# Aggregating one-hot matrices per head: 64 weight columns, two heads in two column halves of the array, three value parts side by side

### What does this kernel compute?

```python
sim = jax.nn.sigmoid(alpha * sim + beta)
max_v = sim.max(axis=2); max_i = sim.argmax(axis=2)
cat_x = jnp.concatenate([xv, jnp.ones((m * l, 1), y.dtype)], axis=1)
cat_c = jnp.concatenate([cv, jnp.ones((m * s, 1), y.dtype)], axis=1)
agg = cat_c.at[idx].add(mv[:, None] * cat_x)      # the aggregation
agg = agg[:, :-1] / agg[:, -1:]
disp = mv[:, None] * agg[idx]                     # given back to the pixels
out = einsum(disp, Wm) + bm
```

### Which lines change?

The aggregation is done for each head by itself: its 64 columns of `hot` are the weights, and all three parts of its values stand side by side as 99 moving columns. The even head of a pair goes to the partitions 0 to 63 of `a_ps` (column half 0 of the array), the odd one to 64 to 127 (half 1). So 24 matmuls of 128 weight columns and 66 moving columns become 16 of 64 weight columns and 99 moving columns. `AGG`, the width of a pair's sums, goes from 66 to 99, and the two products with `zero` from 264 to 396 columns. The parts are now added after a region is complete: ACT copies all sums in one instruction into `held` (which is now laid over `crs`), POOL adds the three parts in two additions (`total`, laid over `csq`), forms `den` and tells DVE by a new semaphore `s_den`.

```diff
-    AGG = 2 * (CH + 1)
+    PARTS = 3
+    AGG = PARTS * (CH + 1)
...
+        held = crs[:, 0:KT * AGG].rearrange("p (k q c) -> p k q c", k=KT, q=PARTS)
+        total = csq[:, K * P:K * P + KT * (CH + 1)].rearrange("p (k c) -> p k c", k=KT)
...
                 pool.wait_ge(s_tread, upto(R))
-                pool.tensor_tensor(aggf[:, :, :], held[:, :, :], cvd[:, n % 2, r], ALU.add)
+                pool.tensor_tensor(total, held[:, :, 0], held[:, :, 1], ALU.add)
+                pool.drain()
+                pool.tensor_tensor(total, total, held[:, :, 2], ALU.add)
+                pool.drain()
+                pool.tensor_scalar(den[:, :, :], total[:, :, CH:CH + 1], 1.0, None, ALU.add).then_inc(s_den, 1)
+                pool.tensor_tensor(aggf[:, :, :], total[:, :, 0:CH], cvd[:, n % 2, r], ALU.add)
                 pool.drain()
                 pool.wait_ge(s_rec, upto(R))
...
                 act.wait_ge(s_agg, upto(R * GROUPS + GROUPS - 1))
-                for j in range(2):
-                    h = slice(64 * j, 64 * j + 64)
-                    nc.scalar.activation(held[h], a_ps[h, :, j * (CH + 1):j * (CH + 1) + CH], ACT.Copy,
-                                              scale=keep_s[h])
-                for j in range(2):
-                    h, c = slice(64 * j, 64 * j + 64), j * (CH + 1) + CH
-                    op = nc.scalar.activation(den[h], a_ps[h, :, c:c + 1], ACT.Identity, scale=keep_s[h],
-                                              bias=ones[h])
-                op.then_inc(s_tread, 1)
+                nc.scalar.activation(held.rearrange("p k q c -> p (k q c)"),
+                                     a_ps.rearrange("p k c -> p (k c)"), ACT.Copy, scale=keep_s).then_inc(s_tread, 1)
...
-                    dve.wait_ge(s_tread, upto(R))
+                    dve.wait_ge(s_den, upto(R))
                     V.reciprocal(den[:, :, :], den[:, :, :]).then_inc(s_rec, 1)
...
                         for kt in range(KT):
-                            for part in range(3):
-                                op = mm(a_ps[:, kt, :], hot[:, G3 % 2, t, kt * P:(kt + 1) * P],
-                                        vpart[:, part, t, 2 * kt:2 * kt + 2, :].rearrange("p h c -> p (h c)"),
+                            for j in range(2):
+                                h = 2 * kt + j
+                                op = mm(a_ps[64 * j:64 * j + 64, kt].rearrange("p (q c) -> p q c", q=PARTS),
+                                        hot[:, G3 % 2, t, h * CENTRES:(h + 1) * CENTRES], vpart[:, :, t, h, :],
                                         start=False, stop=False, skip_group_check=True)
```

More of the change, by code:

```diff
@@ L138, in cluster_block @@
         tab = sb("tab", [P, 2, 3, KT, 2, CH], BF16)
-        held = sb("held", [P, KT, CH])
         aggf = sb("aggf", [P, KT, CH])
@@ L252, in cluster_block @@
         s_rec = sem("totals_inverted")
+        s_den = sem("totals_counted")
         s_grstdn = sem("image_rstd_refined")
```

### Where does the old version spend its time?

How to read it: one execution, slowest core, us unless ns; L and a number is a source line. 1 busy time by engine, 2 the same in 40 slices (tenths; PEclk the granted TensorE clock), 3 DMA queues, 4 the chain that set the end, 5 groups by cost and what they waited for, 6 DMA issues and landing times.

```text
span 5104.5 us, 154703 instructions
## 1 busy us (share of the span) xinstructions
PE 4784.7 (94%) x59984; PEld 4697.0 (92%) x59984; DVE 4082.1 (80%) x8662; ACT 3687.3 (72%) x8683; POOL 3185.3 (62%) x3423
## 2 busy tenths in 40 slices
PE   1999999999999999999999999999999999999950
PEld 1899999999999999999999999999999999999940
DVE  3788888888888888888888888888888878887730
ACT  4877777777777777777777777777777777767621
POOL 1455665666666676666766666766766667666640
PEclk9999999999999999999999999999999999999975
DMA  5333233455555455554555555554555444444238
GB/s 165 84 88 101 81 90 89 123 140 136 148 148 148 129 148 148 148 144 131 148 147 146 139 138 147 145 147 134 145 147 145 135 111 116 117 115 117 80 104 201
DMA packets 1295754, 665.33 MB, mean 130 GB/s; under 512 B 1105952, under 2 KB 1106352, under 8 KB 1295024
## 3 DMA queue, kind: packets, MB, share of 16 engines
q1 hardware_dynamic: 1295024, 655.43, 47.3%
HBM read 395.15 MB, written 260.05 MB: 128 GB/s over the span
## 4 chain that ended last, share of the span: by engine, by line
PE 91%; DMA 2%; ACT 2%; SPq 2%; issue 1%; DVE 1%; POOL 1%; POOLq 0%; ACTq 0%
PE bank L1013 58%; PE bank L1093 9%; PE bank L1115 7%; PE bank L1176 7%; PE bank L1155 5%; PE bank L1147 4%; SPq L342 1%; DMA chunk<-x 1%; DMA out<-fin 1%; DVE pool L866 0%; ACT ysq L800 0%; PE bank L1041 0%; ACT chunk L650 0%; PE bank L1048 0%; DVE gath L914 0%
## 5 line engine op out<-in xcount | busy, mean ns | idle before, releaser
L616 POOL TENSOR_TENSOR xl<-xr,xh 128x512 fp32r<-128x512 f32 x512 | 653.9, 1277 | 1316.9 <-ACT xh L813 1308.0
L787 ACT ACTIVATE yh<-bank,bpf 128x256 fp32r<-128x256 f32 x1024 | 429.4, 471 | 543.6 <-PE bank L1013 542.3
L909 DVE TENSOR_REDUCE rank<-bank 128x8 f32<-128x512 f32 x1024 | 705.3, 691 | 46.8 <-PE bank L1013 13.8
L631 POOL TENSOR_TENSOR vals<-vals,vpart 128x528 f32<-128x528 f32 x512 | 613.9, 1199 | 144.0 <-ACT vpart L823 142.4
L635 POOL TENSOR_TENSOR dl<-dsq,dh 128x512 fp32r<-128x512 f32 x512 | 661.5, 1292 | 63.5 <-ACT dsq L819 63.5
L925 DVE TENSOR_TENSOR hot<-bank,rank 128x512 bf16<-128x512 f32 x1024 | 652.9, 676 | 0.0
L578 POOL TENSOR_TENSOR vpart<-vals,vpart 128x528 bf16<-128x528 f32 x512 | 616.0, 1203 | 40.5 <-ACT vpart L757 38.8
L1013 PE MATMUL bank<-xh,wph 128*128 128x256 f32 x2048 | 619.0, 302 | 13.4 <-POOL xl L616 13.4
L1013 PE MATMUL bank<-dh,wmh 128*128 128x256 f32 x2048 | 625.1, 305 | 3.6 <-POOL dl L635 3.6
L1013 PE MATMUL bank<-ch,yh 128*128 128x256 f32 x2048 | 622.8, 304 | 0.0
L959 DVE SCALAR_TENSOR_TENSOR yl<-bank,bpf,yh 128x256 fp32r<-128x256 f32 x1024 | 448.1, 479 | 199.7 <-ACT ysq L800 199.6
(11 more groups left out here) (170 smaller groups left out, 14644.9 us busy)
## 6 DMA issues: line engine op xcount, KB each, us to landing
chunk<-x SPq DMA_DIRECT2D x512, 256.0 KB, 3.4
xr<-x SPq DMA_DIRECT2D x1024, 128.0 KB, 3.3
mixed<-xr SPq DMA_DIRECT2D x480, 256.0 KB, 2.0
fin<-mixed SPq DMA_DIRECT2D x480, 256.0 KB, 3.1
out<-fin SPq DMA_DIRECT2D x960, 128.0 KB, 3.0
out<-xr SPq DMA_DIRECT2D x64, 128.0 KB, 2.8
wraw<-wp_t SPq DMA_DIRECT2D x1, 512.0 KB, 4.1
ws<-wm_t SPq DMA_DIRECT2D x1, 256.0 KB, 2.8
```

Of the source, the lines that this page charges most:

```text
L616: pool.tensor_tensor(xl[:, G0 % 2], xr[:, G0 % SLOTS], xh[:, G0 % 2].bitcast(F32), ALU.subtract).then_inc(s_xl, 1)
L631: pool.tensor_tensor(vals[:, G2 % 2], vals[:, G2 % 2], vpart[:, 0], ALU.subtract).then_inc(s_r1, 1)
L787: op = nc.scalar.activation(yh[:, m], y_ps[:, m], ACT.Identity, bias=b[:, m:m + 1])
L909: op = V.tensor_reduce(rank[:, t], sims[t], axis=AX.X, op=ALU.max)
```

### What were the times without the change?

| | us |
|---|---|
| median of 3 runs | 5098.84 (5097.33 to 5101.37) |
| profiled execution, its own time | 5106.24 |
| its span, first to last instruction | 5104.5 |
| PE busy | 4784.7 (94%) |
| DVE / ACT / POOL busy | 4082.1 (80%) / 3687.3 (72%) / 3185.3 (62%) |
| mean granted TensorE clock, of full speed | 0.978 |

### Did it help?

Run time went down by 0.93%.

The changed kernel takes 5052.18 us in the median of 4 runs (5050.67 to 5054.44), the kernel before 5100.1 us beside it: a ratio of 0.9907, 95% interval 0.9889 to 0.9924, 48 us faster. A later comparison on another occasion gave 5052.96 against 5097.06 us, 0.9909 (0.9894 to 0.9924). Forecast were 5036 us and 63 us gained; the sign, the place and the step came out as forecast, and about a quarter of the gain did not arrive.

A forecast was written before the change was run, and what follows sets the result against it. PE bounds: 0.14 us less per step times 493 is 69 us, less 4 (zero products) and 2 (region reads), net 63: profiled 5106.24 to 5043, put at 5036 for the median. Own range 5010 to 5060; 8 in 10, 5010 to 5104.

The forecast's parts named there:

- The bound: Whole kernel: PE bounds, busy 4496 of 4500 us; what an aggregation block gains reaches the time nearly whole, in 493 steps.
- Two halves at once: Aggregation: the two column halves stream side by side in bf16 as in float32 block L1048, 45 ns from pair to pair.
- The switch: Into and out of the halves around each aggregation: emptying the array costs 0.09 us each way, now in every step.
- The weight load: Aggregation: loading 64 bf16 columns costs between 9 and 56 ns, taken as 30, hidden under 45 ns of streaming.
- the fixed 80 of the prediction: Weight loads: a fixed 80 ns part, above which 64 float32 columns cost 56 ns and 128 bf16 columns 17.
- Rival (a): Aggregation: loads set each half's pace at 56 to 60 ns; from 1 us slower to 14 us faster; chance 0.27.
- The sum per step: Aggregation, from last mixing matmul to norms' first load: 0.69 us against 0.83, 0.14 us less per step, 69 us in all.
- The wider products with zero: The 64 products with zero have 132 columns more each, costing 4 us.
- Work beside PE: ACT, POOL and DVE at a region's read: ACT saves some 0.8 us, POOL takes longer; 2 us taken off in all.
- DVE is covered: DVE's inversion starts later, at about 2332.6 instead of 2332.23, but `yl` behind it sits idle 0.47 us for ACT anyway.
- The delay on POOL itself: POOL's work after its additions at a region's read, `xl` first, comes 0.4 to 1 us later.
- The prediction's own bound, 32 times 1 us: Region reads: if the cover for the delay were gone, the loss would be 32 x 1 us = 32 us.

### Why was the prediction right, and where it was short?

The bound: right. PE's chain stayed the end, the step shrank by what the block shrank.

Two halves at once, taken from a float32 block with eight occurrences: right, and shown by sending everything to one half. The switch, 0.09 us each way, read from the same block: right to 0.01 us on the way in; two more of them cost 0.23 us with their small matmul.

The weight load: the value that was chosen, 30 ns, was near, and that was in part luck, as its rows left all from 9 to 56 ns open. In the changed kernel the groups of loads by line and form read, to set beside the earlier trace rows:

```profile
L1178 PEld LDWEIGHTS bank<-vpart,hot 128*64 128x64 bf16 x8192 | 211.6, 109 | 69.2 <-issue 5.9
```

109 ns less the fixed 80 of the prediction are 29 for 64 columns, and with little to stream the pace was 31. Rival (a), by which the load would set 56 ns, did not come about. The trace has 109 ns for a load of 64 columns where 128 took 97, so each column loads more slowly in the halves. The Trainium skill, "TensorEngine Tiling (Array Packing)", section "Restrictions", by which column tiling takes the fast weight load away, agrees with that direction. The size does not agree with "TensorE: Matmul & The Clock Gate" of the Trainium skill, section "LDWEIGHTS (loading the stationary operand)", by whose columns / 1.2 in ns one estimates 53 ns for 64 columns, where 31 ns is an upper bound here.

The sum per step: 0.14 us forecast, 0.134 measured. The wider products with zero: 4 us forecast, 3.5 measured.

The step that failed is "Work beside PE", and in it the sentence that DVE is covered, with 2 us for the whole. The delay on POOL itself was forecast well: 0.4 to 1 us, and its read takes 0.5 us longer. What was wrong is that slack would take it up. The read of the earlier trace rows is one of those that fall two steps ahead of a folding, as one in four does; the prediction followed it to `xl` in its own step and not to the folding 23 us later, where ACT has four extra activations and no slack is left. There the 0.5 us arrived whole, and at four foldings 0.6 us of the lower clock came on top. Together some 5.5 us were lost at the foldings. The prediction's own bound, 32 times 1 us, held.

From the first to the last norms block the prediction's sum gives 69 - 4 - 2 = 63 us, the trace 68 - 3.5 - 5.5 - 2 = 57 us, the last 2 being the first 16 steps. That is some 6 of the 16 us between 5036 and 5052. The other 10 lie at the ends of the run or differ from execution to execution: ahead of the first norms block and behind the start of the last the profiled executions have 398.6 us before and 404.3 after, but 398.4 in the repeated run of the changed kernel. What makes them is not shown.

### What carries over to other kernels?

Where two blocks of small products stand side by side and each has at most 64 weight columns per product, or can be cut so, put both into column halves: the emptying of the array is paid once on the way in and once on the way out, so the price per block falls as more blocks share it. A block whose pace is the weight load can gain too: the norms gained 103 us here, the streaming aggregation 48. And when work is moved off the bound engine onto the others, follow the delay on to the step where those are fullest, and do not stop at the step in which it arises: an average of 33% free on POOL said nothing about the folding. Work moved to another engine relieves the first only if the first need not wait for it.

### What did the runs show of the hardware?

A half took its matmuls and loads from the queue about four matmuls ahead of their turn, and not eight: with eight of one half in a row the overlap began at the fifth, and the block took 0.56 us instead of 0.35 (in turn) or 0.70 (single file).

Float32 loads of 64 columns into the two halves run at once: the norms, whose pace is the load, went from 0.87 to 0.43 us.

A switch between halves and the whole array cost about 0.09 us behind the end of the stream, into the float32 block L1048 from bf16 and out of it to float32, and as much from the float32 mixing product into the bf16 aggregation (0.21 us from start to start, of which 0.12 is the stream). Between bf16 blocks two switches cost 0.23 us, with the loads that they bare and the small matmul between them.

The granted clock fell to 0.50 for 3.4 us at four of the seven foldings of the changed kernel, at the one shown after PE had been idle for 0.6 us and had worked through the folding; in the kernel before, where PE goes into the folding without that idle time, it stayed at 1.00 at all seven.
